# A kernel of four graph layers with norms: the reciprocal root as one power on GpSimd, columns spread by the transpose's own read, the loop written out, another order of the stages

### What does this kernel compute?

```python
def _layernorm(x, axis=-1, eps=1e-05):
    m = jnp.mean(x, axis=axis, keepdims=True)
    v = jnp.var(x, axis=axis, keepdims=True)
    return (x - m) / jnp.sqrt(v + eps)

# L0
agg = jnp.einsum('bij,bjf->bif', adj, x) / jnp.maximum(deg, EPS)
out = relu(einsum('bnf,of->bno', concatenate([x, agg], axis=2), W))
# L1: two hypergraph convolutions with a hidden layer of 512 and a norm between them
H = (adj != 0); w = first row of adj
Dn = where(einsum('nce,ne->nc', H, w) > 0, 1 / ..., 0); Be likewise from H.sum(axis=1)
m = Be[:, :, None] * einsum('nce,nch->neh', H, x @ W1.T)
h = layer_norm(relu(Dn[:, :, None] * einsum('nce,neh->nch', H, m) + b1), gamma, beta)
y = hypergraph_conv(h, adj, W2, b2) + x
# L2
w = inv_scale * mask * einsum('bid,bid->bi', q, einsum('bij,bjd->bid', adj, k * mask))
L = softmax(w, axis=1)[:, :, None] * (X @ Wv)
# L3
e = leaky_relu(sj[:, None, :] + si[:, :, None] + ab[0], negative_slope=0.2)
alpha = A * exp(e); transition = alpha / (alpha.sum(-1, keepdims=True) + 1e-12)
for k in range(3):
    H = H + Xk @ Wk[k] + bk[k]
    Xk = einsum('bij,bjd->bid', transition, Xk)
out = relu(H)
# after every layer
x = _layernorm(x + layer(x), axis=-1)
```

### What was edited?

Four things change together.

- The root: GpSimd adds epsilon to the variance and raises the sum to the power -0.5, each in one operation of 128x2. The hidden norm's epsilon goes into the VectorE operation that floors its variance. Logarithm, exponential and the three Newton operations are gone from all five norms.
- The columns: the transpose reads a column of 128x1 as a broadcast of 128x128. The wide copies wb and sib are gone, and dn's wide operation becomes one of 128x2. sj and si are made by one operation for each half, with half of the constant added to both.
- The loop: all steps of all engines are written out.
- The order: TensorE's stages keep their cyclic order, and the step begins elsewhere in it; those of ScalarE, VectorE and GpSimd are placed anew. The load of adj moves from skew 1 to 2.

The declarations of tiles and semaphores are left out here.

```diff
@@ -24,59 +24,38 @@
-NEWTON_A = 0.5 ** (1 / 3)
-NEWTON_S = 1.5 / NEWTON_A
 class Batch:
-    def __init__(self, i, c):
-        self.i, self.c = i, c
-        self.is_first = isinstance(i, int) and c == 0
+    def __init__(self, number):
+        self.c = number
+        self.is_first = number == 0
     def follows(self, n):
-        return not isinstance(self.i, int) or self.c >= n
+        return self.c >= n
     def number(self):
-        return self.i * RING + self.c
+        return self.c
     def count(self, n, k):
-        return self.i * (RING * n) + (self.c * n + k)
+        return self.c * n + k
     def done(self):
-        return self.count(1, 1)
+        return self.c + 1
     def before(self, d=0):
-        return self.count(1, -d)
+        return self.c - d
     def slot(self, ring):
         return self.c % ring
     def dma_done(self, ring):
-        return self.i * (16 * RING // ring) + 16 * (self.c // ring + 1)
+        return 16 * (self.c // ring + 1)
 class Step:
@@ -102,36 +81,23 @@
             self.bn, self.mv, self.shift = sb(f"{name}_bn", [P, KN, 6]), sb(f"{name}_mv", [P, KN, 2]), col("shift")
             self.mean, self.var = self.mv[:, :, 0], self.mv[:, :, 1]
             self.s_bn = sem(f"{name}_stats_ready")
-        self.lnv, self.guess, self.va, self.rs = col("lnv"), col("guess"), col("va"), col("rstd")
-        steps = chain(f"{name}_step", 6 if var is not None else 7)
-        self.s_mv, self.s_lnv, self.s_guess, self.s_va, self.s_vaa, self.s_rs = steps[:6]
-        self.s_shift = steps[-1]
+        self.va, self.rs = col("va"), col("rstd")
+        steps = chain(f"{name}_step", 2 if var is not None else 4)
+        self.s_mv, self.s_rs = steps[0], steps[1 if var is not None else 2]
+        self.s_va, self.s_shift = steps[1], steps[-1]
 def steps_of(eng, stages, after_first=()):
-    def run(batch):
+    first, last = min(s[-1] for s in stages), max(s[-1] for s in stages)
+    for t in range(first, B + last):
         for stage, *norm, skew in stages:
-            b = batch(skew)
-            if b:
+            if 0 <= t - skew < B:
+                b = Batch(t - skew)
                 stage(*norm, b)
                 if b.is_first and stage in after_first:
                     after_first[stage]()
-    first, last = min(s[-1] for s in stages), max(s[-1] for s in stages)
-    head = last + RING
-    rounds = (B + first - head) // RING
-    for t in range(first, head):
-        run(lambda skew, t=t: Batch(0, t - skew) if t >= skew else None)
-    with eng.Fori(0, rounds) as i:
-        for u in range(RING):
-            run(lambda skew, u=u: Batch(i, head + u - skew))
-    for t in range(head + rounds * RING, B + last):
-        run(lambda skew, t=t: Batch(0, t - skew) if t - skew < B else None)
 def resnorm_kernel(nc, at_d, xt_d, xm_d, w_l0_d, w1_d, w2_d, wqk_d, wv2_d, w3_d, wv3_d,
@@ -150,7 +116,7 @@
         ident = sb("ident", [P, P])
         ones = sb("ones", [P, P])
-        eps_ln, ln_a = sb("eps_ln", [P, 1]), sb("ln_a", [P, 1])
+        eps_ln, root = sb("eps_ln", [P, KN]), sb("root", [P, KN])
         w3_raw = sb("w3_raw", [P, KF, 3 * F + 2])
         aw_raw = sb("aw_raw", [P, KF, 2])
         cols = sb("cols", [P, 14])
@@ -399,7 +363,7 @@
                 sp.dma_start(out_d[b.number(), :, :, :], xo[:, b.slot(2), :, :]).then_inc(stored[b.slot(2)], 16)
             load_parameters(0)
-            steps_of(sp, [(load_adj, 1), (load_x, 0), (store, 7)], {load_adj: load_others})
+            steps_of(sp, [(load_adj, 2), (load_x, 0), (store, 7)], {load_adj: load_others})
             for s in stored:
                 sp.wait_ge(s, 16 * B // 2)
@@ -420,6 +384,9 @@
             def cut(m):
                 return slice(m * P, (m + 1) * P)
+            def spread(out, column):
+                return nc.tensor.transpose(out, column.to_broadcast([P, P]), ident[:, :])
             def transposes(ps, src):
@@ -501,10 +468,10 @@
             def l0_dn_rows(b):
                 first(b, ident_in, 16)
-                ready(pe, s_dnb, b)
+                ready(pe, s_dnv, b)
                 ready(pe, s_r0, b)
                 for m in range(KN):
-                    last = nc.tensor.transpose(B0[:, cut(m)], dnb[:, m, :], ident[:, :])
+                    last = spread(B0[:, cut(m)], dnv[:, m:m + 1])
                 last.then_inc(s_dntr, 1)
@@ -603,9 +570,9 @@
             def l2_w_rows(b):
-                ready(pe, s_wb, b)
-                for m in range(KN):
-                    last = nc.tensor.transpose(A2[:, cut(m)], wb[:, m, :], ident[:, :])
+                ready(pe, s_w2, b)
+                for m in range(KN):
+                    last = spread(A2[:, cut(m)], wdot[:, m:m + 1])
                 last.then_inc(s_wtr, 1)
@@ -625,10 +592,10 @@
                     last.then_inc(s_y2mm, 1)
             def l3_si_rows(b):
-                ready(pe, s_sib, b)
+                ready(pe, s_sji, b)
                 ready(pe, s_y2l, b)
                 for m in range(KN):
-                    last = nc.tensor.transpose(B3[:, cut(m)], sib[:, m, :], ident[:, :])
+                    last = spread(B3[:, cut(m)], sji[:, m, 1:2])
                 last.then_inc(s_sitr, 1)
             def l3_y01(b):
@@ -661,9 +628,9 @@
                 last.then_inc(s_p1mm, 1)
             stages = [
-                (l2_w_rows, 3), (l3_p2, 4), (l0_y, 0), (l1_y, 2), (l1_sx, 1), (l3_p1, 4), (l0_az, 0), (l3_tr, 3),
-                (l0_dn, 0), (l2_tr, 2), (l1_r, 1), (l3_y2, 3), (l2_qv, 2), (l0_dn_rows, 0), (l3_si_rows, 3),
-                (l1_v, 1), (l2_agg, 2), (l3_y01, 3), (l1_s, 0),
+                (l3_tr, 4), (l0_dn, 1), (l2_tr, 3), (l1_r, 2), (l3_y2, 4), (l2_qv, 3), (l0_dn_rows, 1),
+                (l3_si_rows, 4), (l1_v, 2), (l2_agg, 3), (l3_y01, 4), (l1_s, 1), (l2_w_rows, 3), (l3_p2, 4),
+                (l0_y, 0), (l1_y, 2), (l1_sx, 1), (l3_p1, 4), (l0_az, 0),
             ]
             steps_of(pe, stages, {l0_y: constants_1, l0_dn: constants_2, l0_dn_rows: constants_3})
@@ -673,20 +640,6 @@
         def _(act):
             def copy(out, src, **kw):
                 return nc.scalar.activation(out, src, ACT.Identity, **kw)
-            def log_var(n, b):
-                if b.is_first:
-                    act.wait_ge(s_memset, 1)
-                ready(act, norms[n].s_mv, b)
-                nc.scalar.activation(norms[n].lnv[:, :], norms[n].var, ACT.Ln,
-                                     bias=eps_ln[:, 0:1]).then_inc(norms[n].s_lnv.sem, 1)
-            def guess(n, b):
-                ready(act, norms[n].s_lnv, b)
-                nc.scalar.activation(norms[n].guess[:, :], norms[n].lnv[:, :], ACT.Exp, scale=-0.5,
-                                     bias=ln_a[:, 0:1]).then_inc(norms[n].s_guess.sem, 1)
             def normalise(n, out, s_out, b):
@@ -848,7 +801,7 @@
                 ready(act, s_sitr, b)
                 reuse(act, s_all, b)
                 for m in range(KN):
-                    last = copy(al[:, m, :], B3[:, 0:N], bias=sj[:, m:m + 1])
+                    last = copy(al[:, m, :], B3[:, 0:N], bias=sji[:, m, 0:1])
                 last.then_inc(s_ez, 1)
             def l3_exp(b):
@@ -880,12 +833,10 @@
                 normalise(3, xo[:, b.slot(2), :, :], s_xo, b)
             stages = [
-                (l3_alh, 5), (log_var, 0, 2), (guess, 0, 2), (log_var, HIDDEN, 3), (guess, HIDDEN, 3),
-                (l3_y01, 5), (l1_sh, 2), (l1_uh, 3), (l2_exp, 4), (l0_x1, 2), (l0_x1h, 2), (l0_split_at, 1),
-                (l3_z3h, 5), (log_var, 2, 4), (l0_z, 1), (guess, 2, 4), (l0_split_x, 0), (log_var, 1, 3),
-                (guess, 1, 3), (l1_sxh, 2), (l2_x3, 4), (l1_x2, 3), (l3_x3th, 4), (l2_x2th, 3), (l1_x2mh, 3),
-                (l1_r1, 2), (l1_r1h, 2), (l3_y2h, 4), (l1_sq, 2), (log_var, 3, 5), (guess, 3, 5), (l2_qv, 3),
-                (l3_ez, 4), (l0_hbh, 1), (l3_exp, 4), (l3_out, 5),
+                (l3_alh, 5), (l3_y01, 5), (l1_sh, 2), (l1_uh, 3), (l2_exp, 4), (l0_x1, 2), (l0_x1h, 2),
+                (l0_split_at, 1), (l3_z3h, 5), (l0_z, 1), (l1_sxh, 2), (l2_x3, 4), (l1_x2, 3), (l3_x3th, 4),
+                (l0_split_x, 0), (l2_x2th, 3), (l1_x2mh, 3), (l1_r1, 2), (l1_r1h, 2), (l3_y2h, 4), (l1_sq, 2),
+                (l0_hbh, 1), (l2_qv, 3), (l3_ez, 4), (l3_exp, 4), (l3_out, 5),
             ]
             nc.scalar.preload_act_table_set("natural_log_exp_and_others")
@@ -912,24 +863,6 @@
                     last = v.bn_aggr(norms[n].mv[:, m, :], norms[n].bn[:, m, :])
                 last.then_inc(norms[n].s_mv.sem, 1)
-            def newton_1(n, b):
-                ready(dve, norms[n].s_guess, b)
-                v.scalar_tensor_tensor(norms[n].va[:, :], norms[n].var, EPS_LN, norms[n].guess[:, :],
-                                       ALU.add, ALU.mult).then_inc(norms[n].s_va.sem, 1)
-            def newton_2(n, b):
-                ready(dve, norms[n].s_va, b)
-                v.tensor_tensor(norms[n].va[:, :], norms[n].va[:, :], norms[n].guess[:, :],
```

(86 more changed lines are left out.)

### Where does the old version spend its time?

One profiled execution on the slowest core, in us unless ns is written; L12 is line 12 of the kernel. 1 busy time (PEld: TensorE's weight loads), 2 busy tenths in 40 slices (PEclk: granted clock), 3 DMA queues, 4 the chain that ended last, 5 costly groups with the idle time before them and its releaser, 6 DMA issues.

```text
span 1018.2 us, 21243 instructions
## 1 busy us (share of the span) xinstructions
PE 938.4 (92%) x6372; PEld 856.0 (84%) x6372; DVE 829.7 (81%) x3142; ACT 756.1 (74%) x1766; POOL 535.1 (53%) x485
## 2 busy tenths in 40 slices
PE   5778999999999899999999899999999899998864
PEld 4767999989999799989999799998999789997763
DVE  6557888898888788978889698887988788898652
ACT  3556788888888688877888688886888678877642
POOL 3434565655555556555556555554656455555312
PEclk9779999999999999999999999999999989999986
DMA  7000111111001111100111111001111101100000
GB/s 281 11 1 11 33 32 43 42 43 42 22 23 43 44 43 42 42 24 22 42 43 42 45 42 43 22 23 44 43 42 43 44 2 43 43 32 11 11 11 21
DMA packets 20685, 39.15 MB, mean 38 GB/s; under 512 B 2641, under 2 KB 3153, under 8 KB 20561
## 3 DMA queue, kind: packets, MB, share of 16 engines
q1 hardware_dynamic: 20560, 37.60, 11.7%
HBM read 29.21 MB, written 8.39 MB: 37 GB/s over the span
## 4 chain that ended last, share of the span: by engine, by line
PE 60%; DVE 19%; ACT 9%; issue 9%; POOL 1%; DMA 0%; DVEq 0%; POOLq 0%; ACTq 0%
PE bank L410 54%; PE bank L428 4%; ACT x L675 3%; DVE norm_bn L905 3%; DVE t L1139 2%; DVE y2l L940 2%; DVE r1l L940 2%; ACT y2h L675 2%; DVE zl L940 2%; ACT r L771 2%; PE bank L631 1%; DVE sib L1201 1%; DVE sj L1200 1%; ACT r1h L675 1%; DVE norm_mv L912 1%
## 5 line engine op out<-in xcount | busy, mean ns | idle before, releaser
L1330 POOL TENSOR_TENSOR t<-x,b_half 128x512 f32<-128x512 f32 x32 | 43.8, 1369 | 117.8 <-ACT x L675 117.8
L682 ACT ACTIVATE norm_lnv<-norm_mv,eps_ln 128x2 f32<-128x2 f32 x128 | 37.8, 295 | 72.8 <-DVE norm_mv L912 72.7
L410 PE MATMUL bank<-w3h,x3th 128*128 128x258 f32 (+1 forms) x256 | 88.4, 345 | 3.3 <-DVE x3tl L940 2.3
L410 PE MATMUL bank<-w3l,x3th 128*128 128x258 f32 (+1 forms) x256 | 87.9, 343 | 0.0
L410 PE MATMUL bank<-w3h,x3tl 128*128 128x258 f32 (+1 forms) x256 | 87.5, 342 | 0.0
L1285 POOL TENSOR_TENSOR r1l<-r,r1h 128x512 fp32r<-128x512 f32 x32 | 41.4, 1294 | 80.6 <-ACT r1h L675 80.6
L1345 POOL TENSOR_TENSOR y<-y,bk_sum 128x512 f32<-128x512 f32 x32 | 41.2, 1287 | 77.3 <-ACT y L675 77.3
L1315 POOL TENSOR_TENSOR al<-al,at 128x512 f32<-128x512 f32 x32 | 41.0, 1282 | 74.4 <-ACT al L856 74.4
L410 PE MATMUL bank<-gh,r1h 128*128 128x258 f32 x256 | 75.8, 296 | 3.7 <-DVE r1l L940 3.7
L410 PE MATMUL bank<-sxh,w1h 128*128 128x256 f32 x256 | 75.2, 294 | 0.0
L410 PE MATMUL bank<-w0h,x0th 128*128 128x512 f32 x128 | 56.9, 445 | 18.2 <-DVE sl L940 10.3
(11 more groups left out here) (208 smaller groups left out, 4074.3 us busy)
## 6 DMA issues: line engine op xcount, KB each, us to landing
xm<-in_xm SPq DMA_DIRECT2D x32, 257.0 KB, 2.9
xt<-in_xt SPq DMA_DIRECT2D x32, 256.0 KB, 2.8
at<-in_at SPq DMA_DIRECT2D x32, 256.0 KB, 2.7
out<-xo SPq DMA_DIRECT2D x32, 256.0 KB, 3.0
w_raw<-in_w SPq DMA_DIRECT2D x1, 768.0 KB, 7.8
x<-in_w_l SPq DMA_DIRECT2D x1, 512.0 KB, 3.6
r<-in_w SPq DMA_DIRECT2D x1, 512.0 KB, 5.4
xo<-in_w SPq DMA_DIRECT2D x1, 512.0 KB, 5.6
```

The source lines that it names most:

```text
L410: return nc.tensor.matmul(out, lhs, rhs, start=start, stop=stop)
L1330: g.tensor_tensor(t1[:, :, :], x1[:, :, :], b2_half[:, :].unsqueeze(1).to_broadcast([P, KN, F]), ALU.add).then_inc(s_x1b, 1)
```

### How fast was the old version?

| what | before |
|---|---|
| median of 3 runs | 1022.07 us (1021.79 to 1023.09) |
| the profiled execution | 1019.99 us, span 1018.2 us, granted clock 0.966 |
| TensorE busy | 938.4 us, 92% of the span, 6372 matmuls |
| VectorE busy | 829.7 us, 81%, 3142 instructions |
| ScalarE busy | 756.1 us, 74%, 1766 instructions |
| GpSimd busy | 535.1 us, 53%, 485 instructions |
| chain that ended last | TensorE 60%, VectorE 19%, ScalarE 9%, issue 9% |

### What did the forecast say?

The prediction took TensorE to bound the kernel and summed 1022 - 19 (loop stalls) - 4 (wait for y2l) - 5 (filling, draining, roots and columns) = 994 us. It forecast 993 us, range 983 to 1008.

### Faster or slower?

Change in run time: +1.3%.

| | before | after |
|---|---|---|
| median | 1021.93 us (1021.56 to 1023.09, 4 runs) | 1035.79 us (1033.6 to 1037.29, 4 runs) |
| ratio to before | | 1.0132, 95% interval 1.0111 to 1.0153 |
| profiled span, granted clock | 1018.2 us, 0.966 | 1033.0 us, 0.976 |
| TensorE, VectorE, ScalarE, GpSimd busy | 938.4, 829.7, 756.1, 535.1 us | 930.2, 794.2, 667.5, 664.8 us |

The account below looks back on a forecast made before the run.

Parts of the forecast that it names:

- That TensorE bounds the kernel and work taken off VectorE pays only where TensorE waits: Steady stretch, 300 to 320 us: TensorE busy 19.80 of 20 us, VectorE 18.13; savings on VectorE or ScalarE pay only there.
- The stalls at the loop's repeats, -19 us: Start of each loop repeat, six stretches: 13.5 us of TensorE lost, about 6 us more by lower clock; writing out removes both.
- The wait for y2l, -4 us: Before the si transposes TensorE waits 31 times, 8.4 us in all; two 128-wide copies leave VectorE, saving 4 us.
- The head, the drain and shorter roots, -5 us: Filling and draining: each reciprocal root ends about 0.5 us sooner, addition near 0.196 us, power 0.5; with shorter column steps, -5 us.
- GpSimd is busy 12.45 of 20 us, so nine such operations a step fit: GpSimd in the steady stretch: its busy share was taken to leave room for nine more small operations a step.
- The strongest way to end slower, 1035 us by a power of 2 us: GpSimd's queue, five powers a step, fills and delays low halves: 1 us lost per step, about 1035 us; slower given 0.04.

### Why was the prediction wrong?

**Main cause.** The change is slower because the work behind the third layer's softmax (t2, two VectorE operations that read both inputs from SBUF) now falls on the moment at which GpSimd runs two low halves, x1l and z3l, back to back. It takes 1447 ns an operation for 482 on average and loses 2.1 us in a steady step. VectorE's queue behind it ends in zl, the low half that TensorE then awaits: 46.4 us in 30 waits, against 3.8 us before. With t2 and the softmax scale put ahead of z3 (the VectorE operation of the fourth layer that had come to stand in front), and nothing else changed, the kernel took 997.12 us in place of 1035.79. With the order kept and x1l and z3l cut to two columns it took 974.96. A steady step takes 29.80 us in the kernel after, 28.47 with t2 ahead, and 28.31 in the old kernel with its loop written out.

**That TensorE bounds the kernel and work taken off VectorE pays only where TensorE waits:** right. VectorE lost 35 us of busy time, though t2's holds alone added 62, and ScalarE lost 89 us. With the hold of t2 cured the kernel was still no faster than the old one with its loop written out, 997.12 against 994.09 us.

**The stalls at the loop's repeats, -19 us:** the mechanism was right and the size too small. The loop alone, written out in the kernel before, brought 27.0 us (1021.12 to 994.09). The two profiles split it: TensorE's idle time fell by 15.5 us (1018.2 less 938.4 against 992.6 less 928.3) where the term had 13.5 from six stretches, and its busy time by 10.1 us, with the granted clock up from 0.966 to 0.974, where the term had 6 for the clock.

**The wait for y2l, -4 us:** TensorE's wait fell from 8.4 to 1.6 us. No run has that part alone.

**The head, the drain and shorter roots, -5 us:** the power takes 0.695 us, not the 0.5 assumed, and the addition 0.195. The chain of a root did get shorter in the sum of its parts (0.89 us for 1.37), but two of the powers stand in GpSimd's queue ahead of the low half of alpha and hold TensorE's product by 0.3 us. No gain of this kind is seen: the whole change with t2 put right, 997.12 us, is no faster than the old kernel with only its loop written out, 994.09 us.

**"GpSimd is busy 12.45 of 20 us, so nine such operations a step fit":** this is the step that failed. They fit by the sum, and GpSimd was nowhere full (13 to 14.5 of 20 us). What counted was which operations lie side by side. The prediction took the new order of VectorE as if it cost nothing: it put z3, 0.85 us, ahead of t2. The gap between t2's start and x1l's had been 0.93 us, and it went to nothing: x1l kept its place in the step, t2 moved, by 0.62 us with the new order and by 0.31 more with the powers. The prediction had no term for that, though the old profile hinted at such holds: the two-column operation of Newton's first step took 466 ns there on average where its neighbours took 155 to 159, and the instance at 513.16 us took 1.31 us beside one low half on GpSimd, from 513.16 for 1.28 us.

**The strongest way to end slower, 1035 us by a power of 2 us:** it had GpSimd's queue full and its low halves late. The time was met by luck and the mechanism only in part. The powers do hold back a low half, at a third of the length assumed, but the queue is not full. With t2 put ahead and all five powers kept, what is left in a steady step is a wait of 0.2 us for an x behind two of the powers. With x1l and z3l on two columns it is none, though there GpSimd has 2.3 us less to do. The powers are a trigger of the loss and little of its price: with a sum of 0.2 us in their place t2 gets 0.30 us ahead of x1l, one of its two operations runs free, and the kernel took 986.53 us.

So the full hold takes three things together: z3 ahead of t2, two powers ahead of the low half of alpha, and two GpSimd operations back to back. Each of them undone or eased gave 29 to 61 us back, where the larger gains, 49 and 61 us, come from the two runs that also leave out work. Without the powers half of the hold stays. How the remaining difference splits between powers, columns and order is not settled, since no run has the columns or the powers alone in the old order.

### What carries over to other kernels?

When an order changes, or work moves to GpSimd, list VectorE's operations with two SBUF inputs and look in the order of time at what GpSimd runs beside each: there a hold costs up to the whole GpSimd operation, 1.3 us here, however idle both engines are by their busy share. Keep such an operation beside a gap of GpSimd, or let one with a PSUM input stand there. Size does not protect it: norm 0's shift has two elements a partition and took 1.09 us for 0.16 in every steady step of the kernel after, unseen only because nothing waited for it. A hardware loop's repeat is worth pricing by itself: writing it out was worth 2.7% here.

### What did the runs show of the hardware?

- GpSimd's power on 128x2 takes 695 ns, its addition 195 ns: the power costs 0.5 us more for two elements a partition.
- Which engine is held goes by who comes first. Where t2 and x1l started at the same time, t2 waited for all of x1l (1.58 us); with t2 0.49 us ahead, t2 was free and x1l took 1529 ns on average for about 1300. A VectorE operation with one input in PSUM (z3, 480 ns) and the statistics (418 ns) kept their times in all runs shown. Two-column operations with one tensor in SBUF did not: the floor of dn (dmax) takes 0.16 us at its shortest and took 1.29 us from 516.45 beside a GpSimd low half from 516.41, in the run without the power, and the softmax scale took 693 ns on average for 230 in the run with t2 ahead.
- A repeat of the loop left VectorE without an instruction for 2.7 us at most in one place, in the row of the statistics 13.5 us in 5 stalls; written out it was 1.2 us of idle time in all, and no stall from fetching the longer program is seen.
- TensorE's transposes of a column read as a broadcast take 271 or 272 ns (medians); those of the real copies took 271 and 272 ns for w and dn, and 286 for si.
